# Cross-attention and mixture-of-experts: normalising chunks on another engine, and an earlier first shared slot

### What is the reference?

```python
# 4096 rows of 128; cross-attention with 16 heads of 8, over 64 keys
x = x + _L0_xattn_ref(_layernorm(x), ctx_1024, ctx_1024, mask, Wq, Wk, Wv, Wo)
x = x + _L0_ffn_ref(_layernorm(x), ln_g, ln_b, Wr, W1, W3, W2, W1s, W3s, W2s)

# _L0_ffn_ref: h is layernorm(x) * ln_g + ln_b
logits = h @ Wr                                   # 7 experts
top_vals, top_idx = jax.lax.top_k(logits, 2)
gates = jax.nn.softmax(top_vals, axis=-1)
ye = silu(xe @ W1) * (xe @ W3) @ W2               # xe: the chosen rows, up to 366 of each expert
shared = silu(h @ W1s) * (h @ W3s) @ W2s          # every row
out = routed + shared
```

### What does the change do?

GpSimd normalises chunks 0 and 1, in steps 30 and 31, in place of ScalarE in steps 31 and 33. To have the scales by then, it makes those of tiles 0 to 23 in steps 28 and 29 in place of 28 to 31. The preparation of unit 0 (its split by ScalarE, scaling and low part by VectorE) moves into steps 33 and 34, the transposes of chunk 1 into step 34, and the first slot of the shared expert to the front of step 35, ahead of the output projection of tile 31. The scales of tiles 24 to 31 are made by GpSimd, between chunk 3 and chunk 5.

```diff
--- before.py
+++ after.py
@@ -448,7 +448,7 @@
                 for t in range(c * CH, (c + 1) * CH):
                     ins = pool.tensor_scalar(t_sb[:, c % 2, t % CH, :], x_sb[:, t, :], rstd[:, t:t + 1],
                                              shift[:, t:t + 1], ALU.mult, ALU.add)
-                ins.then_inc(t_ready[1], 1)
+                ins.then_inc(t_ready[c % 2], 1)
 
             def lower_unit(n):
 
@@ -488,8 +488,11 @@
             def step(i, k):
                 if live(i + 1):
                     spread_k(i + 1, (k + 1) % 2)
-                if 0 <= i - NT + 4 < 4:
-                    token_scale(0, SPLIT, i - NT + 4)
+                if i in (NT - 4, NT - 3):
+                    for part in range(2):
+                        token_scale(0, SPLIT, 2 * (i - NT + 4) + part)
+                if i in (NT - 2, NT - 1):
+                    normalise_chunk(i - NT + 2)
                 if 0 <= i < NT - GROUP:
                     input_scale(i // GROUP + 1, i % GROUP)
 
@@ -503,6 +506,8 @@
             pipeline(pool, step, {0: later_consts})
             lower_shared()
             normalise_chunk(3)
+            for part in range(4):
+                token_scale(SPLIT, NT, part)
             normalise_chunk(5)
             lower_unit(1)
             normalise_chunk(7)
@@ -731,8 +736,7 @@
                 shared_slot(0, 0)
 
 
-            pipeline(pe, step, {NT + 1: lambda: to_hidden(0), NT + 3: lambda: to_hidden(1)})
-            first_slot()
+            pipeline(pe, step, {NT + 1: lambda: to_hidden(0), NT + 2: lambda: to_hidden(1), NT + 3: first_slot})
             for n in range(NC):
                 for f in range(FB):
                     slot = n * FB + f
@@ -857,11 +861,10 @@
 
             def start_unit():
                 split_unit(0)
-                normalise_chunk(2)
-
-            pipeline(act, step, {NT - 3: lambda: split_weights(0),
-                                 NT - 1: lambda: normalise_chunk(0), NT + 1: lambda: normalise_chunk(1)})
-            start_unit()
+
+
+            pipeline(act, step, {NT - 3: lambda: split_weights(0), NT + 1: start_unit})
+            normalise_chunk(2)
 
             def silu_slot(n, f):
                 width = unit_width(n)
@@ -1054,9 +1057,7 @@
                 lower_unit(0)
                 scale_chunk(1)
 
-            pipeline(dve, step, {NT - 1: index_tables})
-            first_chunk()
-            second_chunk()
+            pipeline(dve, step, {NT - 1: index_tables, NT + 1: first_chunk, NT + 2: second_chunk})
             def keep_logits(c):
                 dve.wait_ge(routed, c + 1)
                 dve.tensor_copy(logits[:, c * CH:(c + 1) * CH, :],
@@ -1199,16 +1200,10 @@
                     ins = dve.tensor_tensor(w_low[:, m % 2, k, :], w_float(m)[k], w_high[:, m % 2, k, :].bitcast(F32), ALU.subtract)
                 ins.then_inc(w_low_ready, 1)
 
-            start_token_scales(SPLIT, NT)
             for slot in range(HIDDEN_SLOTS):
                 for c in CHUNKS_OF_SLOT[slot]:
                     keep_logits(c - 2)
                     scale_chunk(c)
-
-                    if c < 1 + NEWTON:
-                        refine_scales(slice(SPLIT, NT), 1)
-                    elif c == 1 + NEWTON:
-                        finish_scales(slice(SPLIT, NT), 1).then_inc(t_scaled, 1)
                 gate_slot(slot // FB, slot % FB)
                 if slot == HIDDEN_SLOTS - 2:
                     place_tables()
```

### What did one profiled run look like?

How to read it: one execution, slowest core, us unless ns; L and a number is a source line. 1 busy time by engine, 2 the same in 40 slices (tenths; PEclk the granted TensorE clock), 3 DMA queues, 4 the chain that set the end, 5 groups by cost and what they waited for, 6 DMA issues and landing times.

```text
span 323.7 us, 11935 instructions
## 1 busy us (share of the span) xinstructions
PE 277.1 (86%) x4969; PEld 235.2 (73%) x4969; DVE 225.5 (70%) x514; ACT 156.9 (48%) x309; POOL 141.7 (44%) x281
## 2 busy tenths in 40 slices
PE   3598988999998988976699999999999999999700
PEld 2477776777876777755477887788888999999700
DVE  4859887999988877893586848975546676666200
ACT  3168666777777766884552253212124434443100
POOL 6445444455544444570151011101017778655564
PEclk9969999999999999999599999999999999999955
DMA  7911333233333330001222011101002323223222
GB/s 203 282 41 36 101 102 96 83 103 109 114 97 91 85 90 15 4 17 55 67 82 62 2 32 32 34 0 32 22 14 74 85 82 47 28 25 34 26 24 24
DMA packets 26822, 20.66 MB, mean 64 GB/s; under 512 B 2496, under 2 KB 23744, under 8 KB 26768
## 3 DMA queue, kind: packets, MB, share of 16 engines
q1 hardware_dynamic: 23072, 17.14, 18.4%
q0 software_dynamic: 3696, 2.76, 6.6%
HBM read 14.25 MB, written 5.64 MB: 61 GB/s over the span
## 4 chain that ended last, share of the span: by engine, by line
PE 62%; DVE 11%; issue 10%; DMA 7%; POOL 5%; ACT 3%; POOLq 1%; SPq 0%; DVEq 0%; ACTq 0%
PE turned_probs L584 10%; PE turned_probs L713 8%; PE bank L599 7%; DMA out_rows<-ye,to_row 5%; PE scores L694 5%; PE scores L576 5%; PE scores L696 4%; PE scores L695 4%; POOL out_rows L533 4%; PE bank L671 4%; PE scores L570 4%; PE bank L554 3%; PE bank L615 2%; PE bank L550 2%; DVE gated L1177 2%
## 5 line engine op out<-in xcount | busy, mean ns | idle before, releaser
L870 ACT ACTIVATE silu<-scores 128x512 f32<-128x512 f32 (+1 forms) x60 | 32.4, 540 | 87.2 <-PE scores L696 83.3
L1177 DVE TENSOR_TENSOR gated<-silu,scores 128x512 f32<-128x512 f32 (+1 forms) x60 | 36.9, 615 | 34.4 <-ACT silu L870 31.4
L462 POOL TENSOR_TENSOR k_masked<-qk,slot_mask 128x512 f32<-128x512 f32 x32 | 33.3, 1042 | 57.6 <-issue 42.1
L694 PE MATMUL scores<-unit_parts,w_high 128*128 128x512 f32 (+1 forms) x120 | 49.3, 411 | 5.0 <-DVE unit_parts L1031 3.8
L958 DVE TENSOR_REDUCE row_max<-scores 128x16 f32<-128x1024 f32 x32 | 39.2, 1224 | 16.3 <-PE scores L576 15.9
L789 ACT ACTIVATE probs_t<-turned_probs 128x1024 f32<-128x1024 f32 x32 | 32.8, 1024 | 35.1 <-PE turned_probs L584 35.1
L713 PEld LDWEIGHTS turned_probs<-w_sb,gated 128*128 128x128 f32 x352 | 45.4, 191 | 4.0 <-DVE gated L1177 2.1
L713 PE MATMUL turned_probs<-w_sb,gated 128*128 128x128 f32 x352 | 46.7, 275 | 0.5 <-DVE gated L1177 0.4
L696 PE MATMUL scores<-unit_parts,w_low 128*128 128x512 f32 (+1 forms) x120 | 44.0, 367 | 0.0
L695 PE MATMUL scores<-unit_parts,w_high 128*128 128x512 f32 (+1 forms) x120 | 44.0, 366 | 0.0
L533 POOL DMA_INDIRECT out_rows<-ye,to_row x21 | 32.7, 1558 | 17.3 <-DMA out_rows<-ye,to_row 12.7
(11 more groups left out here) (181 smaller groups left out, 477.2 us busy)
## 6 DMA issues: line engine op xcount, KB each, us to landing
w_sb<-in_w SPq DMA_DIRECT2D x21, 256.0 KB, 2.8
xc_t<-in_turned SPq DMA_DIRECT2D x32, 128.0 KB, 2.2
normed<-t_sb SPq DMA_DIRECT2D x8, 256.0 KB, 2.4
out_rows<-x_sb SPq DMA_DIRECT2D x8, 256.0 KB, 2.3
x_sb<-in_x SPq DMA_DIRECT2D x2, 256.0 KB, 4.1
x_sb<-in_x SPq DMA_DIRECT2D x1, 512.0 KB, 5.1
shared_room<-normed,from_row POOLq DMA_INDIRECT x21, 2.6
out_rows<-ye,to_row POOLq DMA_INDIRECT x21, 3.3
```

What stands on the lines that cost most here:

```text
L462: pool.tensor_tensor(k_masked[:, par, :, :], qk[:, par, 1, :].unsqueeze(1).to_broadcast([P, J, P]), slot_mask[:, :].unsqueeze(2).to_broadc ...
L694: pe.matmul(into, w_high[:, m % 2, k, columns], high, start=True, stop=False)
L1177: dve.tensor_tensor(gated[:, n % 2, f, 0:width], silu[:, f % 2, 0:width], bank[2 * (f % 2) + 1][:, 0:width], ALU.mult).then_inc(gated_read ...
```

### How long did it take before?

| What | Before |
|---|---|
| Median time | 322.36 us (321.77 to 322.94, 3 runs) |
| Profiled execution, its own time | 325.46 us |
| Its span in the profile | 323.7 us |
| Mean granted TensorE clock | 0.955 |
| Busy: TensorE, VectorE, ScalarE, GpSimd | 277.1, 225.5, 156.9, 141.7 us |
| TensorE busy in 150 to 155, 155 to 160, 160 to 165, 165 to 170 us | 2.11, 3.40, 4.60, 5.00 us |
| Granted clock in the same four stretches | 0.97, 0.50, 0.85, 1.00 |

### What was expected?

The prediction took a drain of short steps handed between engines, not TensorE, as the bound; 2.6 us for the earlier slot, less 1.5, plus 0.5, made 1.6 us gained: 320.8 us, with 319.2 to 322.6 us 8 times in 10.

### Faster or slower?

Faster: a run takes 1.2% less time than it did.

The changed kernel takes 318.99 us, the median of 4 runs (317.91 to 319.80), against 322.65 us before (with a fourth run, 321.77 to 324.19). The ratio is 0.9879, with a 95% interval of 0.9831 to 0.9928: faster by 3.7 us, with 2.3 to 5.5 us inside the interval. The profiled execution took 319.04 us, its span 317.2 us.

What follows compares the result with a forecast made beforehand.

Steps and rivals of the forecast that it cites:

- The first slot about 3 us earlier: End of attention: unit 0 no longer waits for the last output projections, so the first slot starts near 153.5 us.
- ScalarE's first chunk worth little, its second nothing by itself: Drain: removing ScalarE's first normalising gives 0.2 to 0.3 us; removing the second alone gives nothing, unit 0's split replacing it.
- Half a microsecond for a shorter time at half clock and for VectorE's small operations: VectorE's freed small operations and a shorter time at half clock return about half a microsecond.
- 1.5 us given back at chunk 5, behind GpSimd's scales: Shared expert: last scales ready near 164 us, chunk 5 near 165.8 us; TensorE loses about 1.5 us.
- The sum: Whole kernel: 2.6 - 1.5 + 0.5 = 1.6 us gained, and the lead should last to the end.
- The way to the other side: GpSimd's chain slows beside VectorE's large operations; chunks 5, 7 and unit 1 delay TensorE 4 us or more: 323.5 us.

### Why was the prediction right on the cause and wrong on the size?

The main cause is the order. Putting the first slot of the shared expert ahead of the last output projection, with its input (unit 0, the rows of chunk 0) prepared inside the last steps of the attention, is enough by itself: that reordering alone took 319.58 us against 324.17 us, a ratio of 0.9854 (0.9812 to 0.9895), where the whole change gave 0.9879 (0.9831 to 0.9928). Moving two chunks to GpSimd alone gave 0.9959 (0.9920 to 0.9998). The prediction was 320.8 us with 319.2 to 322.6 us as its range; measured were 318.99 us. It foresaw the direction and 1.6 us of gain; the medians say 3.7 us. Its sum was an earlier first slot (2.6 us net), less a wait behind GpSimd's scales (1.5 us), plus a shorter time at half clock and fewer small operations on VectorE (0.5 us). The last term failed most. The traces are compared from VectorE's subtraction of tile 27, up to which both kernels are the same, to the product on VectorE in the eleventh slot of the shared expert, called slot 10.

- **The first slot about 3 us earlier.** Right. Counted from that subtraction, the first shared matmul came at 26.17 us in place of 29.16.
- **ScalarE's first chunk worth little, its second nothing by itself.** Nothing measured speaks against it. With both moved to GpSimd and the old order kept, the first shared matmul came 0.8 us sooner, but two traces of the kernel before differ by 0.9 us there (29.16 and 30.09 us).
- **Half a microsecond for a shorter time at half clock and for VectorE's small operations.** This is the mis-sized term: where it had 0.5 us, the traces show 1.9 us by the start of the second slot. From the first matmul of the first slot to that of the second it took 161.99 - 156.60 = 5.39 us before and 153.86 - 150.37 = 3.49 us after. In the first slot the matmuls start 0.43 us apart before, at a granted clock of 0.50, and 0.23 us apart after, at 1.00: about 1.2 us in six matmuls. The freed VectorE counts as well: with the last scales back on VectorE, and the clock at 1.00 too, the same way took 4.81 us, as TensorE waited 1.25 us for VectorE's copy of the router's logits. So at the second slot TensorE led by 4.9 us (161.99 - 127.44 = 34.55 against 153.86 - 124.20 = 29.66 us), where the prediction had 2.6 + 0.5 = 3.1. And the kernel before can do worse than in the trace that I read: in its second trace the clock was 0.50 and 0.76 through 155 to 165 us, and the same stretch to slot 10 took 63.7 us, not 61.1.
- **1.5 us given back at chunk 5, behind GpSimd's scales.** Half right. TensorE did wait 1.18 us for chunk 5; GpSimd's chain took from 152.94 to 158.92 us, 6.0 us where 6.8 were estimated, and began 28.7 us after the subtraction where the forecast put it at 29.6 (157 - 127.44). But the waits for stores were missed: with the normalised chunks in two buffers, chunk 4 waited for the store of chunk 2 (TensorE lost 1.26 us to it) and chunk 6 waited 3.10 us for the store of chunk 4. Of the lead of 4.9 us, 2.8 us were left at slot 10. With the new order alone, and the scales still on VectorE, nothing was lost behind the second slot: the lead was 2.9 us at the first matmul, at the second slot and at slot 10.
- **The sum.** 3.1 less 1.5 was the estimate; the pair of traces shows 4.9 less 2.1, so 2.8 us at slot 10 and 3.3 us at the end, where the medians say 3.7. Against the second trace of the kernel before it would be 5.3 us at slot 10, so one pair of traces does not fix the size. Behind slot 10 TensorE is nearly always busy and the lead lasts, as foreseen.
- **The way to the other side**, a slow chain on GpSimd that holds everything up by 4 us. It did not come; the chain's operations started 0.29 us apart.

The 6.5 us between the two profiled spans must not be credited to the change: 3.2 us of it arose before the change acts, at VectorE's subtraction of tile 27 (127.44 against 124.20 us), and a second trace of the unchanged kernel was as early there (123.49 us).

GpSimd's part in the last scales was no gain by the traces. With them back on VectorE the stretch to slot 10 was 57.2 us, against 58.35 us, while the times, 0.9846 and 0.9879 of the kernel before, don't separate. GpSimd's scales gain TensorE 1.3 us between the first and the second slot and lose 2.1 us from there to slot 10. Four buffers for the normalised chunks in place of two left it at 58.7 us, since chunks 5 and 6 then waited for GpSimd's scales; with four buffers and VectorE's scales together it was 56.7 us. One trace of each stands behind these figures. Chunk 5 holds tiles 20 to 23 and needs none of these scales, so GpSimd could normalise it ahead of them. No run tried this; it would put the scales, which chunk 6 needs, later.

What stays open: how much of the gain is clock. All three traces with the old order have the clock at 0.50 through 155 to 160 us, in the first shared slots; all five with the new order have it at 1.00 there; in three of them it is at 1.00 from 150 us on, in the two others 0.79 and 0.66 through 150 to 155 us, in their first slot. No run held the clock fixed, so this goes with the order but was not isolated.

### What carries over to other kernels?

Where a pipeline drains, look for work of the next stage whose inputs are already complete and put it ahead of the last steps on the bottleneck's engine: the order alone gave as much as the whole change here. Before crediting an earlier start in full, list every later wait that it runs into (a buffer's store, a scale, a copy on another engine): taking away the waits for stores alone gained nothing here, as the wait for the scales stood right behind. And compare two traces from a point that both programs share, since whole spans here differed by 3 us ahead of any change.

### What did the runs show of the hardware?

- The granted clock at the end of the attention differed between two executions of one program, the kernel before: 0.50 through 155 to 160 us in both, but 0.85 and 0.76 through 160 to 165 us, and 1.00 or 0.69 through 140 to 145 us. In both, TensorE had been busy for about 2.1 of the 5 us from 150 to 155 us. The Trainium skill, in "TensorE: Matmul & The Clock Gate", section "Wait — 56ns, not 53.3ns?", states a start-to-start distance of 426.7 ns for 512 columns at half clock and 215.7 ns at full; the traces show 0.43 and 0.23 us, so the first agrees and the second is a little longer here.
- Normalising one chunk on GpSimd took 1.75 us as a rule, but 2.27 us for chunk 3 in the changed kernel, with VectorE's subtraction of the low part (0.68 us, two SBUF inputs) beside it. The Trainium skill, in "GPSIMD Engine Reference", section "1. Specifications", says that GpSimd shares its SBUF interfaces with VectorE and contends with its instructions of two SBUF inputs; the number is in line with that, which no run here isolated.
- A store of 256 KB held its buffer for 3.16 and 3.80 us in the chain of waits, where the page of the profile gives 2.8 us as the median from issue to landing.
